# A graph network kernel: chain blocks beside the scatters, the last hop in two parts, a final stage that rolls on

## What was changed

1. The chain's first seven turns ("dense0") run in the opening stage, beside the scatter of the table, without their mask and statistics steps. Their statistics, and the edge branch's, are taken in the attention gather stage. The third convolution has one chain turn beside each block turn, not two.
2. The join's three products per tile become one: VectorE first adds the scaled node and message parts (two instructions per group).
3. The final stage does the same, so a chunk has one centring product of four tiles and one more VectorE instruction. Its steps are arranged by lags, chunk by chunk, and go on across turns. 28 of its turns run beside the first message hop, after one opening turn, and 21 beside the last hop.
4. The last hop stores its rows to a table; a stage "put" behind it loads them and scatters them to the output.

```diff
+DENSE0 = NI
 DENSE1 = 3 * NI + 2
...
+        def stats_load(p, i, c):
+            nc.sync.dma_start(cols(w2, p, c), columns(p["x"], p, i, c)).then_inc(R(f"ld{c}"), 16)
+            load_mask(p, i, c)
...
+        def stats_pe(p, i, c):
+            pe = nc.tensor
+            g = i * CH + c + 1
+            pe.wait_ge(R(f"ld{c}"), dat(p, f"ld{c}", (i + 1) * 16))
+            pe.wait_ge(R(f"mk{c}"), dat(p, f"mk{c}", (i + 1) * 16))
+            pe.wait_ge(R("rn"), dat(p, "rn", g - 2))
+            pe.wait_ge(R("qn"), dat(p, "qn", g - CH))
+            pe.matmul(stats_bank(p, c), WN[:], cols(w2, p, c, D + 1), start=True, stop=True).then_inc(R("pn"), 1)
...
+        def stats_act(p, i, c):
+            act = nc.scalar
+            g = i * CH + c + 1
+            k = i * CH + c
+            act.wait_ge(R("pn"), dat(p, "pn", g))
+            act.activation(cols(wx, p, c), stats_bank(p, c), ACT.Relu, bias=col[:, B_N:B_N + 1],
+                           accum_out=stN[:, 0, ds(k, 1)]).then_inc(R("rn"), 1)
+            act.wait_ge(R("rn"), dat(p, "rn", g))
+            act.activation(cols(wx, p, c), cols(wx, p, c), ACT.Square,
+                           accum_out=stN[:, 1, ds(k, 1)]).then_inc(R("qn"), 1)
...
             with pe.Fori(0, NI) as i:
                 for j in range(NJ):
                     g = i * NJ + j
-                    for r in "mrs":
-                        pe.wait_ge(S(f"{r}{j}"), at(p, f"{r}{j}", (i + 1) * 16))
+                    pe.wait_ge(S(f"s{j}"), at(p, f"s{j}", (i + 1) * 16))
+                    pe.wait_ge(S("u"), at(p, "u", g + 1))
                     pe.wait_ge(S("y"), at(p, "y", before(i, j)))
                     for t in range(TG):
                         o = ps[:, OB + j % 2, t * P:(t + 1) * P]
                         e = slice(t * P, (t + 1) * P)
-                        pe.matmul(o, join_buf(j % 2)[:, 0, e], cent[:], start=True, stop=False)
-                        pe.matmul(o, join_buf(j % 2)[:, 1, e], AN[0:D], start=False, stop=False)
-                        ins = pe.matmul(o, (wc, wq)[j % 2][0:D + 2, 2 * GW + t * P:2 * GW + (t + 1) * P], AM[:],
-                                        start=False, stop=True)
+                        ins = pe.matmul(o, (wc, wq)[j % 2][0:D + 2, 2 * GW + t * P:2 * GW + (t + 1) * P], CM[:],
+                                        start=True, stop=True)
                     ins.then_inc(S("cv"), 1)
...
+        def joined(p, i, j):
+
+            dve = nc.vector
+            g = i * NJ + j
+            x = join_buf(j % 2)
+            dve.wait_ge(S(f"m{j}"), at(p, f"m{j}", (i + 1) * 16))
+            dve.scalar_tensor_tensor(out=x[:, 0], in0=x[:, 1], scalar=col[:, A_N:A_N + 1], in1=x[:, 0],
+                                     op0=ALU.mult, op1=ALU.add).then_inc(S("th"), 1)
+            dve.wait_ge(S("th"), at(p, "th", g + 1))
+            dve.wait_ge(S(f"r{j}"), at(p, f"r{j}", (i + 1) * 16))
+            dve.scalar_tensor_tensor(out=x[:, 2], in0=x[:, 2], scalar=col[:, A_M:A_M + 1], in1=x[:, 0],
+                                     op0=ALU.mult, op1=ALU.add).then_inc(S("u"), 1)
 
         def join_dve(p):
             with nc.vector.Fori(0, NI) as i:
+                joined(p, i, 0)
                 for j in range(NJ):
+                    if j + 1 < NJ:
+                        joined(p, i, j + 1)
                     ln_sum(p, i, j)
                     if j:
                         ln_scale(p, i, j - 1)
                 ln_scale(p, i, NJ - 1)
...
+        def put_pool(p):
             pool = nc.gpsimd
...
+            for i in range(NI):
                 for j in range(NJ):
...
+                    if i:
+                        pool.wait_ge(S(f"w{j}"), at(p, f"w{j}", i * (16 * TG)))
+                        pool.nop(nofuse=True)
+                        pool.sem_inc(S(f"o{j}"), 16)
+                    pool.wait_ge(S(put_key(i, j)), at(p, put_key(i, j), (i // 3 + 1) * 16))
+                    pool.nop(nofuse=True)
+                    for t in range(TG):
+                        k = (i * NJ + j) * TG + t
+                        pool.indirect_dma_start(
+                            a["out"], bass.IndirectOffsetOnAxis(ap=go_i[:, k:k + 1], axis=0),
+                            put_ring(i)[:, j, t, :], None, bounds_check=N - 1, oob_is_err=False).then_inc(S(f"w{j}"), 16)
...
+        def end_back(i, c, lag):
+
+            return (i, c - lag) if c >= lag else (i - 1, c - lag + CH)
+
+        def end_walk(lags, p, i, between, opening=False):
+
+            for c in range(CH):
+                for step, lag in lags:
+                    if c >= lag or not opening:
+                        step(p, *end_back(i, c, lag))
+                if c % 2:
+                    between(c // 2)
...
+        def end_store(p, i, c):
+            sp = nc.sync
+            sp.wait_ge(R("y"), dat(p, "y", i * CH + c + 1))
...
+        def end_next(p, i, c):
+            sp = nc.sync
+            if not is_last(p, i):
+                sp.wait_ge(R("un"), dat(p, "un", i * CH + c + 1))
+                sp.nop(nofuse=True)
+                load_end(p, i + 1, c)
+
+        END_SP = ((end_next, 1), (end_store, 3))
...
+        def end_product(p, i, c):
+            pe = nc.tensor
+            pe.wait_ge(R(f"ld{c}"), dat(p, f"ld{c}", (i + 1) * 16))
+            pe.wait_ge(R("y"), dat(p, "y", i * CH + c + 1 - CH))
+            pe.matmul(bank(p, c), WN[0:D], cols(w2, p, c), start=True, stop=True).then_inc(R("pn"), 1)
+
+        def end_rows(p, i, c):
+            pe = nc.tensor
+            pe.wait_ge(R("un"), dat(p, "un", i * CH + c + 1))
+            for q in range(CR):
+                ins = pe.matmul(ps[0:p["sub"], DB + c, q * P:(q + 1) * P], part(wh, p, c, q, D + 1), CN[:],
+                                start=True, stop=True)
+            ins.then_inc(R("p3"), 1)
+
+        END_PE = ((end_product, 0), (end_rows, 2))
...
+        def end_root(p, i, c):
             act = nc.scalar
             sc, bi = (1.0, 0) if p["row0"] else (1.0 + EPS, 1)
...
+            act.wait_ge(R("s1"), dat(p, "s1", i * CH + c + 1))
+            act.activation(small(dsd, p, c), small(dss, p, c), ACT.Sqrt,
+                           bias=epsc[0:p["sub"], bi:bi + 1], scale=sc / D).then_inc(R("d1"), 1)
+
+        def end_relu(p, i, c):
+            act = nc.scalar
+            act.wait_ge(R("pn"), dat(p, "pn", i * CH + c + 1))
+            act.activation(cols(wh, p, c), bank(p, c), ACT.Relu, bias=col[:, B_N:B_N + 1]).then_inc(R("rn"), 1)
+
+        def end_square(p, i, c):
+            act = nc.scalar
+            act.wait_ge(R("p3"), dat(p, "p3", i * CH + c + 1))
+            act.activation(rowbuf(wq, p, c), bank_rows(p, c), ACT.Square).then_inc(R("q1"), 1)
+
+        END_ACT = ((end_root, 3), (end_relu, 0), (end_square, 2))
...
+        def end_scale(p, i, c):
+            dve = nc.vector
+            g = i * CH + c + 1
+            dve.wait_ge(R("d1"), dat(p, "d1", g))
+            dve.reciprocal(small(drs, p, c), small(dsd, p, c)).then_inc(R("r1"), 1)
+            dve.wait_ge(R("r1"), dat(p, "r1", g))
+            dve.wait_ge(R(f"ro{c}"), dat(p, f"ro{c}", i * 16))
+            dve.tensor_tensor(rowbuf(wc, p, c), bank_rows(p, c), over_row(small(drs, p, c), p),
+                              ALU.mult).then_inc(R("y"), 1)
+
+        def end_sum(p, i, c):
+            dve = nc.vector
+            dve.wait_ge(R("rn"), dat(p, "rn", i * CH + c + 1))
+            dve.scalar_tensor_tensor(out=cols(wh, p, c), in0=cols(wh, p, c), scalar=col[:, A_N:A_N + 1],
+                                     in1=cols(w2, p, c), op0=ALU.mult, op1=ALU.add).then_inc(R("un"), 1)
+
+        def end_total(p, i, c):
+            dve = nc.vector
+            dve.wait_ge(R("q1"), dat(p, "q1", i * CH + c + 1))
+            dve.tensor_reduce(small(dss, p, c), rowbuf(wq, p, c), AX_X, ALU.add).then_inc(R("s1"), 1)
+
+        END_DVE = ((end_scale, 3), (end_sum, 0), (end_total, 2))
...
-        add_dense("dense1", chain_sig + " pn rn qn", turns=DENSE1, **nodes)
-        add_dense("dense2", chain_sig + " pn rn qn", turns=ND - DENSE1, t0=DENSE1, **nodes)
+        add_dense("dense0", chain_sig, turns=DENSE0, **{**nodes, "last": "c2", "slots": dict(ld=1, o=1, rp=1, rq=1)})
+        add_dense("dense1", chain_sig + " pn rn qn", turns=DENSE1, t0=DENSE0, **nodes)
+        add_dense("dense2", chain_sig + " pn rn qn", turns=ND - DENSE0 - DENSE1, t0=DENSE0 + DENSE1, **nodes)
+        add_dense("stats", "pn rn qn", turns=DENSE0, all=ND, turn=TURN, sub=NSUB, x=X2T, last="qn", slots=dict(ld=1, mk=1))
...
-        add_pass("emlp", "cv th out", slots=(0, 1, 0, 0, 0), kind="emlp")
...
-                 table=T[2], s=T[2], r=XD, own=True, w=wE, W=W["3"], tail="ln", out=T[3], beside=beside("dense2", NI + 1, 2))
...
+        add_pass("emlp", "cv th sq", slots=(0, 1, 0, 0, 0), kind="emlp")
...
         add_pass("hop1", "S seg z cv out", NJ, GS, slots=(TG, 0, 0, 0, 1), kind="conv", gather=(gi_i,),
```

(160 more changed lines are left out.)

94 lines of the change are left out of this document (52 added, 42 removed).

## What the kernel has to compute

```
edge_index = jnp.stack([src, dst])
x = _layernorm(x + gcn3(x, edge_index))           # three GCN convolutions with ReLU between
x = _layernorm(x + gat(x, edge_index))            # attention, softmax per destination, tanh
x = _layernorm(x + mp(x, edge_index, edge_attr))  # agg + node_feat
x = _layernorm(x + 0.5 * mean_agg(x) + 0.5 * mean_agg(mean_agg(x)))

def _mlp(h, W, b, gamma, beta):                   # batch norm: over all rows
    h = jax.nn.relu(h @ W + b)
    mu = jnp.mean(h, axis=0)
    var = jnp.mean(jnp.square(h - mu), axis=0)
    return gamma * (h - mu) * jax.lax.rsqrt(var + EPS) + beta

node_feat = _mlp(x, W_node, ...)                  # all nodes
edge_feat = _mlp(edge_attr, W_edge, ...)          # all edges
message = _mlp(concat([x[row], x[col], edge_feat], 1), W_msg, ...)
agg = segment_sum(message, col)
```

## The kernel as it stood

| | |
|---|---|
| time, median of three runs | 5875.91 us (5854.97 to 5879.49) |
| the profiled execution, its own time and its span | 5875.39 us, 5873.6 us |
| TensorE busy, matmuls | 3921.1 us, 67% |
| VectorE busy | 2972.0 us, 51% |
| ScalarE busy | 2196.1 us, 37% |
| GpSimd busy | 2082.3 us, 35% |
| a chunk of the final stage on VectorE: total, reciprocal, scale | 553, 167, 557 ns |
| the same on ScalarE: ReLU, square, root | 670, 490, 290 ns |

### One profiled run, no edit

The page is one execution under the profiler, slowest core; times in us unless marked ns, Lnnn a source line. Parts: engine busy times, 40 slices in busy tenths (PEclk is TensorE's granted clock), DMA queues, the critical chain, the costliest instruction groups (busy, mean ns, idle before and its releaser), DMA issues. The chain is left out here.

```text
span 5873.6 us, 89940 instructions
## 1 busy us (share of the span) xinstructions
PE 3921.1 (67%) x22528; PEld 2988.2 (51%) x22528; DVE 2972.0 (51%) x9995; ACT 2196.1 (37%) x4898; POOL 2082.3 (35%) x2160
## 2 busy tenths in 40 slices
PE   4248778788788777778501555886668888895332
PEld 1035555566566665655401552665556666674332
DVE  2025555555455576766555873344434444445553
ACT  3226565544355555555400764121004333341000
POOL 3757677500144322220173000551000433104776
PEclk9999899999898888988855777787669888896555
DMA  1023466555444444443342336333434433345442
GB/s 45 2 52 95 115 165 166 154 141 137 110 119 124 108 121 117 122 114 92 94 113 72 101 98 178 102 116 100 118 104 138 120 115 111 116 143 99 70 70 54
DMA packets 1007091, 635.89 MB, mean 108 GB/s; under 512 B 859443, under 2 KB 944738, under 8 KB 1006840
## 3 DMA queue, kind: packets, MB, share of 16 engines
q1 hardware_dynamic: 937976, 549.28, 33.9%
q0 software_dynamic: 68992, 85.36, 7.3%
HBM read 315.91 MB, written 320.33 MB: 108 GB/s over the span
## 5 line engine op out<-in xcount | busy, mean ns | idle before, releaser
L329 POOL DMA_INDIRECT ringG<-T,stg x980 | 941.7, 961 | 2945.4 <-DVE stg L338 2655.4
L468 PE MATMUL ps<-Wd,ringG 128*96 128x128 f32 x1960 | 409.9, 326 | 542.9 <-issue 250.6
L468 PEld LDWEIGHTS ps<-Wd,ringG 128*96 128x96 f32 x1960 | 318.5, 202 | 604.1 <-issue 604.1
L368 DVE TENSOR_TENSOR_SCAN zT<-keepT,zT,ps 96x512 f32<-96x512 f32 x343 | 435.7, 1270 | 328.4 <-PE ps L468 230.9
L517 ACT ACTIVATE sdv<-mv,epsc 128x4 f32<-128x4 f32 x196 | 58.3, 297 | 930.8 <-DVE mv L404 930.3
L1721 DVE TENSOR_REDUCE dss<-wq 125x4 f32<-125x384 f32 (+1 forms) x252 | 139.3, 553 | 508.4 <-ACT wq L1704 508.4
L1684 PE MATMUL ps<-AN,wh 97*125 97x128 f32 (+1 forms) x2016 | 386.8, 272 | 0.0
L1683 PE MATMUL ps<-cent,w 96*125 96x128 f32 (+1 forms) x2016 | 386.1, 272 | 0.0
L1462 PE MATMUL ps<-cent,wx 96*125 96x128 f32 x1600 | 351.4, 305 | 39.2 <-DVE wh L1532 38.4
L1463 PE MATMUL ps<-W3C,wh 97*125 97x128 f32 x1600 | 341.8, 298 | 0.0
L1541 DVE TENSOR_TENSOR wq<-wq,wc 125x384 f32<-125x384 f32 x200 | 103.7, 556 | 464.4 <-ACT wq L1507 463.8
(11 more groups left out here) (344 smaller groups left out, 9589.8 us busy)
## 6 DMA issues: line engine op xcount, KB each, us to landing
ringS<-T SPq DMA_DIRECT2D x294, 192.0 KB
T<-ringO SPq DMA_DIRECT2D x245, 192.0 KB, 2.2
wx<-in_xT SPq DMA_DIRECT2D x200, 187.5 KB
T<-wc SPq DMA_DIRECT2D x200, 187.5 KB
T<-wq SPq DMA_DIRECT2D x200, 187.5 KB
X2T<-w SPq DMA_DIRECT2D x200, 187.5 KB, 5.6
w<-X2T SPq DMA_DIRECT2D x200, 187.5 KB
out_x<-wc SPq DMA_DIRECT2D x200, 187.5 KB
```

What stands on the lines that cost most here:

```text
L329: pool.indirect_dma_start(ring[:, j, t, :], None, table, bass.IndirectOffsetOnAxis(ap=stg[:, k, TG * j + t:TG * j + t + 1], axis=0)).then_ ...
L368: dve.tensor_tensor_scan(zT[0:D, b], keepT[0:D, ds(g * GW, GW)], ps[0:D, ZB + b], last, ALU.mult, ALU.add).then_inc(S("z"), 1)
L468: ins = pe.matmul(o, ringG[:, j, t], Wd[:, b, t], start=True, stop=not p["own"])
```

## Forecast, written ahead of the run

It took the final stage alone as bound by TensorE, the join as waiting for loads, the last hop without scatters as bound by VectorE. Sum: 5876 - 195 - 65 - 140 = 5476, so 5480 us, range 5400 to 5590.

## Measured

The edit saved 3.1% of the run time.

The changed kernel takes 5691.39 us (median of 4 runs, 5680.98 to 5695.46), against 5877.7 us before in the same comparison. The ratio is 0.9688, 95% interval 0.9661 to 0.9716: 3.1% faster, 186 us, where 396 us had been forecast.

The account below looks back on a forecast made before the run.

Parts of the forecast that it names:

- Chain turns beside the scatters: Opening stage and third convolution: seven chain turns fit into about 280 us, 70 us per block turn; net -195 us.
- Join: Join stage: one product instead of three shortens each buffer's cycle, 7.0 to about 5.6 us per group, -65 us.
- Source table: Final-stage chunks for the edges' sources: one centring product, one more VectorE sum, about 2.4 us per chunk; -13 us.
- first hop: First message hop: 64 us per turn instead of 76, -80 us; the 250 us of final turns alone vanish.
- Last hop: Last hop without scatters: bound by VectorE, 70 us per turn, 490 us for seven instead of 538; -48 us.
- Scatters alone: Stage behind the last hop: 196 scatters at about 1.3 us each, +250 us.
- The way to slower that was named: Final stage's rolling order serialises both hops to 105 us per turn, chain slows beside scatters: 5930 us; slower: chance 0.03.

## Afterwards

### Why the prediction was wrong

The direction was right. The size was not, and two steps of the mechanism failed: 186 us faster, where 396 us had been forecast (5480 us, range 5400 to 5590). The main cause of the measured gain is the first part of the change alone: with only the seven chain turns moved beside the opening scatters, the statistics beside the attention gather, and one chain turn instead of two beside each block turn of the third convolution, the kernel takes 5649.82 us against 5878.85 us, 229 us less. The rest of the change adds 42 us to that. Point by point:

- **Chain turns beside the scatters: held, and larger.** The forecast was -195 us; the stages up to the join lost 231 us. It had allowed 15 us for the longer opening stage, and there was no lengthening: 198 GpSimd instructions in 264 us, 199 before, with the seven turns done before the scatters were. A block turn of the third convolution was put at 70 us and takes about 65, from 100, so that stage with its tail fell from about 897 to 661 us. The spare time lay where the profile had shown idle VectorE and TensorE beside busy GpSimd.

- **Join (49 groups of 512 rows, each loaded, summed, multiplied, normed and stored): the step that failed.** The prediction said that one product instead of three shortens each buffer's cycle, from 7.0 to 5.6 us per group, -65 us. The join got 60 us longer (342 to 402 us). No engine's work explains that: per group TensorE is busy 2.07 us and VectorE 4.2 us (181 us for 43 groups), of 8.1 us. The prediction reckoned with work and buffers, and not with the order in which the engines wait. The new VectorE sum waits for a load; in VectorE's order it stands ahead of the work whose result SyncE stores; and in SyncE's order that store stands ahead of the next load. So only one load is in flight. With SyncE's loads issued two groups ahead, and nothing else altered, the join takes 277 us, 5.6 us per group, and the kernel 5573.0 instead of 5691.39 us. That this is the forecast's 5.6 us is in part luck: the forecast had SyncE's order as it was, and the kernel before, with that order, had TensorE waiting for loads 119 of 300 us; what the one product saves by itself no run shows. The Trainium skill, DMA: Bandwidth & Descriptors, section Rules for kernel authors, says to issue a DMA early and wait on its semaphore late. The trace agrees: in the changed kernel VectorE waited for a load in each of 43 groups, 157 us in a window of 350 us; with the loads issued a group earlier it waited 51 us in 250 us, over 45 groups.

- **Source table (the final stage's chunks for the edges' sources, before the first hop) and first hop: right in kind, the first hop's gain put too high.** Forecast: 2.4 us per chunk and 64 us per block turn. Measured: 2.3 and 69 us. Source table -24 us (forecast -13); first hop with the final turns out of its tail -292 us (forecast -330). The final turns alone behind that hop, 250 us before, are gone from it as forecast; what is short is the 12 us per block turn that the rolling order was to bring in the hop itself, of which 7 came.

- **Last hop: the second step that failed.** The prediction took it as bound by VectorE, 70 us per turn and 490 us in all. VectorE's work was sized rightly (397 us busy in 540), but the stage took 582 us. It had left out that the final turns bring their own loads and stores into a hop whose gathers fill the DMA engines; it put that at nothing. Most of these gathers' indices are one and the same row of zeros, and they took 34.1% of the 16 engines, against 8.1% for about the same bytes in the first hop; SyncE's issues took up to 10 us, and the load of the residual behind them went out 20 us late. With the indices spread over 128 zero rows the share is 7.9%, no issue takes over 0.84 us, the hop takes 518 us, and the kernel 5631.68 us, 60 us less. The same alteration in the kernel before brings nothing (5878.01 against 5878.85 us), so this cost was exposed by the change. The remaining 28 us over the forecast are a size, 74 us per turn instead of 70; VectorE is busy 396 of 480 us there, and no run shows what the rest is. The page of before had a sign of it: the last hop moved 67 GB/s with a DMA share of 0.41, the first 116 GB/s with 0.40. The Trainium skill, same page, section Issuing engines are not separate DMA queues, says that the DMAs of SyncE and GpSimd run on the same 16 engines and interleave. The trace agrees: in that hop SyncE's queue took 37.5% and GpSimd's 34.1% of the same 16 engines.

- **Scatters alone: nearly right, and the trade was not weighed.** They take 264 us (forecast 250). The prediction did add the terms: -250 for the final turns alone, -48 and +250 for the hop. It did not ask what those final turns would cost alone at their new rate. At 2.3 us a chunk, 84 chunks are 193 us, and the hop in one piece is 536 us; in two pieces it is 582 + 264 = 846 us. With the hop in one piece again and the rolling final stage kept, the kernel takes 5581.9 us, 109 us less than with the split. Some 60 of these 109 us are the one-row gathers of the step above: with their rows spread, the split kernel is still 50 us behind.

- **The way to slower that was named did not come.** It was both hops at 105 us per block turn and 5930 us in all; they took 69 and 83 us (582 / 7). The 5930 us also do not follow from the forecast's own terms, by which two hops of 735 us instead of 448 and 490 would give 5476 + 532 = 6008 us. The ways in which time was really lost, in the join and in the DMA engines, were not among those named.

The difference between forecast and measurement, by spans: 125 us in the join, 91 in the last hop, 38 in the first hop and 14 in the scatters, less 36 in the chain and 11 in the source table, 221 us in all. That is the distance from the forecast's single terms, which sum to -401 us, to the -180 us of the two spans. With both costs taken out together the kernel takes 5506.08 us, which lies within the forecast range, though not by the forecast's terms: the chain gave 36 us more than they say, and the hops and the scatters less.

What stays open: why a gather of one row is slow. The runs show that it is, and that the address alone makes the difference, not where in the memory system the time goes. Open too: what the join of the kernel before would take with its loads issued a group earlier.

### What to carry to other kernels

When a wait is moved from one engine to another, draw the whole ring: what stands behind the wait in that engine's order, which store depends on it, and which load stands behind that store. Two buffers hide little if the ring lets only one load out.

Work that is put beside an idle resource must be checked against every resource of its host stage, the DMA engines too: a stage that moves few bytes with a high DMA share has something slow in it that costs nothing until somebody shares it. And price the work to be hidden at its new, faster rate before paying for the place to hide it.

### What the runs showed of the hardware that was not expected

- Indirect gathers of 128 rows of 384 bytes took the DMA engines about five times as long when most of their indices were one row: 34.1% of 16 engines in 540 us for 178 gathers, against 7.9% in 470 us for 179 with the same bytes and the zero row spread over 128 rows. GpSimd's own time does not show it: on the page of after a gather of that hop has a mean of 971 ns, those of the other passes 968 ns. The factor belongs to this mix with other traffic: the same spreading took 147 us from the engines' time here, and 82 us (144 to 62) in the kernel before, where only the hop's own loads ran beside.
- SyncE's DMA issue was not of constant length: 0.3 to 0.5 us in the first hop (DMA share 0.45), up to 9.98 us in the last hop with one-row gathers and final turns (DMA share 0.98 from 5175 to 5185 us), and everything behind it in SyncE's order was late by that much. It takes both: with the rows spread the longest issue there was 0.84 us, and with one-row gathers but no final turns beside them 0.46 us.
- With two thirds of its matmuls in the join gone, TensorE, busy 89 of 350 us, was granted 0.50 of its clock there (1.2 GHz); before, busy 185 of 300 us, it was granted 0.69. So a group's products take 2.07 us instead of 4.2 (185 us for 44 groups), about half, not a third.
